# Mamba scan: the inflow of three steps in sixteen made by TensorE, and the last experts' first two Silu made of Exp and Ln

**Profiler page.** One profiled execution on the slowest core, in us unless ns is written; L12 is line 12 of the kernel. 1 busy time (PEld: TensorE's weight loads), 2 busy tenths in 40 slices (PEclk: granted clock), 3 DMA queues, 4 the chain that ended last, 5 costly groups with the idle time before them and its releaser, 6 DMA issues.

```text
span 1100.1 us, 11087 instructions
## 1 busy us (share of the span) xinstructions
PE 932.5 (85%) x2909; PEld 547.9 (50%) x2909; DVE 822.2 (75%) x1163; ACT 602.8 (55%) x1095; POOL 679.1 (62%) x469
## 2 busy tenths in 40 slices
PE   6869976688889957899999999987577787887997
PEld 3324432233337725688888888732223333335775
DVE  4895437999965568666666666587999999986755
ACT  5756675300356754455565555686444545545556
POOL 3030134699852133577777777619999999962773
PEclk9989998699999968899999999998788988897999
DMA  2000120000020004377666667302334334424251
GB/s 82 1 0 1 50 77 18 0 0 1 0 71 1 11 19 101 94 157 152 138 151 153 148 141 156 90 0 76 106 108 113 113 103 114 106 72 105 70 145 39
DMA packets 33449, 84.68 MB, mean 77 GB/s; under 512 B 4352, under 2 KB 14208, under 8 KB 29216
## 3 DMA queue, kind: packets, MB, share of 16 engines
q1 hardware_dynamic: 33408, 84.20, 30.5%
HBM read 82.22 MB, written 1.97 MB: 77 GB/s over the span
## 4 chain that ended last, share of the span: by engine, by line
PE 36%; DVE 16%; ACT 3%; issue 3%; POOL 1%; DVEq 0%; ACTq 0%; POOLq 0%
PE ps L630 35%; DVE y L3167 5%; DVE g L3167 5%; DVE tmp L2468 1%; DVE g L2468 1%; DVE rstd L2468 1%; ACT rstd L1440 1%; DVE ps L2468 1%; POOL g L2424 1%; ACT g L1440 1%; ACT ps L1440 1%; DVE normed L2468 0%; ACT sq L1440 0%; ACT parts L1440 0%; DVE g L3123 0%
## 5 line engine op out<-in xcount | busy, mean ns | idle before, releaser
L630 PE MATMUL ps<-parts 128*128 128x512 f32 x1704 | 416.5, 403 | 17.5 <-DVE g L2468 6.2
L630 PEld LDWEIGHTS ps<-parts 128*128 128x128 f32 x1704 | 321.6, 190 | 107.1 <-issue 18.3
L630 PE MATMUL ps<-g,arena 128*128 128x512 f32 (+2 forms) x408 | 191.2, 608 | 26.6 <-POOL g L2351 15.1
L1440 ACT ACTIVATE g<-ps 128x512 f32<-128x512 f32 (+1 forms) x216 | 127.3, 596 | 147.5 <-PE ps L630 143.1
L2302 POOL TENSOR_TENSOR parts<-g,parts 128x512 fp32r<-128x512 f32 x112 | 144.4, 1290 | 60.8 <-ACT parts L1440 57.9
L2468 DVE TENSOR_TENSOR ps<-g,ps 128x512 f32<-128x512 f32 x160 | 111.3, 695 | 94.5 <-PE ps L630 72.8
L1440 ACT ACTIVATE ps<-g,small 128x512 f32<-128x512 f32 x131 | 89.8, 688 | 98.3 <-DVE y L3167 52.9
L630 PEld LDWEIGHTS ps<-g,arena 128*128 128x128 f32 (+1 forms) x408 | 76.9, 197 | 133.1 <-issue 88.9
L1440 ACT ACTIVATE parts<-g 128x512 fp32r<-128x512 f32 (+3 forms) x243 | 125.9, 547 | 24.7 <-DVE g L2468 17.6
L2424 POOL TENSOR_TENSOR g<-g,arena 128x1024 f32<-128x1024 f32 x48 | 113.7, 2396 | 0.1
L2468 DVE TENSOR_TENSOR g<-ps,g 128x512 f32<-128x512 f32 (+1 forms) x140 | 98.9, 706 | 18.1 <-DVE ps L2468 3.3
(11 more groups left out here) (226 smaller groups left out, 1182.2 us busy)
## 6 DMA issues: line engine op xcount, KB each, us to landing
g<-coef_scratch SPq DMA_DIRECT2D x56, 512.0 KB, 6.2
arena<-bc_scratch SPq DMA_DIRECT2D x48, 256.0 KB, 3.3
g<-in_moe_dram SPq DMA_DIRECT2D x34, 192.0 KB, 4.7
g<-coef_scratch SPq DMA_DIRECT2D x24, 256.0 KB, 5.5
sq<-bc_scratch SPq DMA_DIRECT2D x24, 256.0 KB, 3.3
arena<-coef_scratch SPq DMA_DIRECT2D x24, 256.0 KB, 4.3
g<-bc_scratch SPq DMA_DIRECT2D x16, 256.0 KB, 3.3
g<-in_rope_dram SPq DMA_DIRECT2D x1, 2048.0 KB, 8.7
```

The source lines that it names most:

```text
L630: return nc.tensor.matmul(o, lhsT, rhs, start=start, stop=stop, **kw)
L1440: return nc.scalar.activation(o, i, func, **kw)
```

**Starting point.**

| what | value |
|---|---|
| device time, median of 3 runs | 1103.71 us (1103.08 to 1105.82) |
| the profiled execution | 1102.07 us, span 1100.1 us |
| PE busy | 932.5 us (85%) |
| DVE busy | 822.2 us (75%) |
| POOL busy | 679.1 us (62%) |
| ACT busy | 602.8 us (55%) |
| mean granted TensorE clock | 0.929 |

**Reference program.**

```python
# Mamba block
xc = conv(x_ssm) + conv_b;  x_act = silu(xc)
delta = softplus(x_act @ dt_proj_w.T + dt_proj_b)
B_p, C_p = split(x_act @ x_proj_w.T)
A = -exp(A_log)
def step(h, inp):                       # over the tokens
    u_i, d_i, B_i, C_i = inp
    h = exp(d_i[..., None] * A) * h + (d_i * u_i)[..., None] * B_i[:, None, :]
    return h, einsum('bdn,bn->bd', h, C_i)
y = (ys + x_act * D_param) * silu(z)
out = y @ out_proj_w.T
# experts of the last layer
comb = weights of the 4 best of 16 experts, from sigmoid(xf @ gate_w.T)
h = silu(einsum('td,eid->tei', xf, w1)) * einsum('td,eid->tei', xf, w3)
y = einsum('tei,edi,te->td', h, w2, comb)
z = silu(xf @ ws1.T) * (xf @ ws3.T) @ ws2.T
```

**Change tried.** Steps 8, 10 and 14 of each sixteen take their inflow from TensorE. The setup turns B and delta x u so that tokens lie on the partitions; ScalarE makes a diagonal matrix of B for such a step, and TensorE multiplies the turned delta x u by it, into the PSUM banks that held the decays, while ScalarE writes that step's decays to the SBUF home of the inflow. GpSimd takes the product with C in every odd step but the last (31 of 64, 24 before). The first two gates of the last experts are clipped by VectorE, put through Exp, Ln and Exp by ScalarE, and multiplied by the gate again; the order of the work of the last chunk is changed around them.

```diff
-BY_POOL = [s for s in range(STEPS) if s % 16 in (1, 3, 6, 8, 11, 13)]
+BY_POOL = [s for s in range(STEPS - 1) if s % 2 == 1]
+BY_PE = [s for s in range(STEPS) if s % 16 in (8, 10, 14)]
+B_ROWS = [s for s in range(STEPS) if s not in BY_PE]
...
# TensorE
+            def b_turned():
+                for c in range(CHUNKS):
+                    for a in range(TILES):
+                        at = 256 + (c * TILES + a) * 16
+                        last = mm(ps[:, 0, at:at + 16], bc_whole[:, c * N + a * P:c * N + (a + 1) * P], ident[0:96, 0:16])
+                last.then_inc(s["dut_bank"], 1)
+
+            def du_into(bank, c, half):
+
+                for a in (2 * half, 2 * half + 1):
+                    for i in range(2):
+                        at = (a % 2 * 2 + i) * P
+                        last = nc.tensor.transpose(ps[:, bank, at:at + P], g[:, 6 + i, c * N + a * P:c * N + (a + 1) * P],
+                                                   ident)
+                last.then_inc(s["dut_bank"], 1)
...
+            def du_turn(c, half):
+
+                pe.wait_ge(s["du_ready"], c + 1)
+                if c >= 2:
+                    pe.wait_ge(s["x_ready"], x_at(7) + c - 1)
+                if half:
+                    pe.wait_ge(s["x_parts"], turned_parts(c, 1))
+                du_into(4, c, half)
+
+            def inflow_by_pe(step):
+                c = step // 16
+                pe.wait_ge(s["x_parts"], diag_parts(step))
+                for i in range(2):
+                    pe.wait_ge(s["hs_done"], 2 * step + i - 2)
+                    for a in range(TILES):
+                        last = mm(flow(step, i)[:, a * P:(a + 1) * P], du_turned(c, a, i),
+                                  b_diag(step)[:, a * P:(a + 1) * P])
+                    last.then_inc(s["x_bank"], 1)
...
             for step in range(STEPS):
                 c, n = step // 16 - 1, step % 16
+                if step + 1 in BY_PE:
+                    inflow_by_pe(step + 1)
                 if step - 3 in BY_POOL:
                     sum_n(step - 3)
...
+                if step + 1 < STEPS and step + 1 not in BY_POOL:
+                    spread_c(step + 1)
...
-                    if n == 6:
+                    if n == 7:
                         post6_var(c)
...
-                if step + 1 < STEPS and step + 1 not in BY_POOL:
-                    spread_c(step + 1)
+                if c < 2 and n in (11, 15):
+                    du_turn(c + 2, n // 15)
...
             gate_up7(1)
-            pre7_var(3)
             coef_turned7(0)
             coef_turned7(1)
+            pre7_var(3)
             router7(3)
...
# ScalarE
+                    if step in BY_PE:
+                        act.wait_ge(s["hs_done"], 2 * step - 6)
+                    elif 2 * step + i >= 3:
...
+            def diag_of_b(step):
+                act.wait_ge(s["x_parts"], 1)
+                if by_pe(step) > 2:
+                    act.wait_ge(s["x_bank"], 2 * (by_pe(step) - 2))
+                for a in range(TILES):
+                    at = (step // 16 * TILES + a) * 16 + step % 16
+                    last = f(b_diag(step)[:, a * P:(a + 1) * P], ident, ACT.Copy, scale=b_by_token[:, at:at + 1])
+                last.then_inc(s["x_parts"], 1)
...
+            def sigmoid_of(n):
+
+                act.wait_ge(s["exp_clipped"], 2 * CHUNKS + n + 1)
+                chain(f(silu7(n), silu7(n), ACT.Exp, scale=-1.0))
+                chain.wait()
+                chain(f(silu7(n), silu7(n), ACT.Ln, bias=one))
+                chain.wait()
+                f(silu7(n), silu7(n), ACT.Exp, scale=-1.0).then_inc(s["sg_ready"], 1)
...
             input7_hi(2)
+            sigmoid_of(0)
             post6_square(3)
             post6_root(3)
             pre7_square(3)
-            pre7_root(3)
             coef_copied7(0)
             coef_copied7(1)
+            pre7_root(3)
+            sigmoid_of(1)
+            hidden_hi(0)
             sigmoid7(1)
             for n in range(len(TURNS7)):
-                silu(n)
-                if n:
+                if n >= 2:
+                    silu(n)
+                if n >= 2:
                     hidden_hi(n - 1)
...
# GpSimd
-                        if step + 4 < STEPS:
+                        if step + 4 in B_ROWS:
                             b_times_du(step + 4)
...
# VectorE
-                    ins = v.tensor_tensor_scan(states(step % 4)[:, i, :], decays(step, i), inflow(step)[:, i, :],
+                    if step in BY_PE:
+                        dve.wait_ge(s["x_bank"], 2 * by_pe(step) + i - 1)
+                    ins = v.tensor_tensor_scan(states(step % 4)[:, i, :], decays(step, i), flow(step, i),
...
+                if n < 2:
+                    chain(tt(silu7(n), silu7(n), ps[:, 4 if n == 0 else 7, :]))
+                    chain.wait()
...
+            def clip_gate7(n):
+
+                dve.wait_ge(s["g_bank"], TURN7 + n + 1)
+                v.tensor_scalar(silu7(n), ps[:, 4 if n == 0 else 7, :], -80.0, None, ALU.max).then_inc(s["exp_clipped"], 1)
...
             h_back7(2)
+            group_scores7(0)
             gate(CHUNKS - 1)
+            clip_gate7(0)
+            group_order7(0)
             clip7(2)
-            group_scores7(0)
-            group_order7(0)
             kept7(0)
+            chosen7(0)
             add_back6(3)
-            chosen7(0)
+            clip_gate7(1)
+            glu7(0)
             h_back7(3)
             clip7(3)
+            glu7(1)
```

More of the change, by code:

```diff
@@ L98 @@
 D_STEPS = (7, 11)
-BY_POOL = [s for s in range(STEPS) if s % 16 in (1, 3, 6, 8, 11, 13)]
+BY_POOL = [s for s in range(STEPS - 1) if s % 2 == 1]
+BY_PE = [s for s in range(STEPS) if s % 16 in (8, 10, 14)]
+B_ROWS = [s for s in range(STEPS) if s not in BY_PE]
+B_LOADED = 16 * len(B_ROWS) // 4
 LAYOUT = [
@@ L262, in sandwich @@
             comb_bank comb_ready sc_bank coef_ready ct_bank ct_ready g_bank u_bank sg_ready t_ready
-            hid_ready e_done rows_stored row_loaded0 row_loaded1 a_ready xs_bank xs_ready conv_ready
-            xa_ready z_bank z_ready dt_bank dt_ready dl_ready du_ready bc_bank bc_step dt_clipped bcp_ready b_copied
-            cb_bank da_ready db_ready hs_done hc_ready hc_pool c_loaded0 c_loaded1 sum_done carry_saved
+            hid_ready e_done rows_stored row_loaded0 row_loaded1 a_ready in_bank xs_ready conv_ready
+            za_ready dt_bank dt_ready dl_ready du_ready bc_bank bc_step exp_clipped bcp_ready b_copied
+            cb_bank da_ready db_ready hs_done hc_ready hc_pool c_loaded0 c_loaded1 sum_done carry_saved x_parts dut_bank x_bank
             x_hi_ready x_split gu_hi_ready gu_split d_hi_ready d_split hh_ready hl_ready sc_copied qr_ready
@@ L430, in decays, with flow, b_copy, du_turned @@
         def decays(step, i):
-            return ps[:, DA_BANKS[(2 * step + i) % 3], :]
+            return inflow(step)[:, i, :] if step in BY_PE else flow_bank(step, i)
+        def flow(step, i):
+            return flow_bank(step, i) if step in BY_PE else inflow(step)[:, i, :]
         def two_halves(home, k):
             return home[:, 2 * k * N:2 * (k + 1) * N].rearrange("p (i n) -> p i n", i=2)
-        def b_copy(step):
-            home = arena[0][:, 1792:3840] if step < 48 else g[:, 8, :]
-            return home[:, step % 4 * N:(step % 4 + 1) * N]
+        def b_copy(use):
+            return arena[0][:, 1792 + use % 4 * N:1792 + (use % 4 + 1) * N]
+        def du_turned(c, a, i):
+            at = c % 2 * 1024 + a * 2 * P + i * P
+            return g[:, 8, at:at + P]
+        def b_diag(step):
+            use = BY_PE.index(step) % 2
+            return arena[1][:, 3072 + use * N:3072 + (use + 1) * N]
+        b_by_token = arena[1][:, 128:384]
+        def flow_bank(step, i):
+            return ps[:, DA_BANKS[(2 * step + i) % 3], :]
         def inflow(step):
@@ L458, in by_dve, with by_pe, of_rows, turned_parts @@
             return step + 1 - by_pool(step)
+        def by_pe(step):
+            return sum(k <= step for k in BY_PE)
+        def of_rows(step):
+            return step + 1 - by_pe(step)
+        def turned_parts(c, part):
+            return 1 + part if c == 0 else 3 + 5 * (c - 1) + 3 + part
+        def diag_parts(step):
+            return 3 + 5 * (step // 16) + BY_PE.index(step) % 3 + 1
         block = ctx.enter_context(nc.Block())
@@ L516, in _ @@
                     for step in range(STEPS):
-                        k = step % 4
                         if step == 4:
@@ L524, in _ @@
                             sp.wait_ge(s["rows_stored"], 96)
[L525 to L532, removed]
+                        if step not in BY_PE:
+                            use = of_rows(step) - 1
+                            if use >= 4:
+                                sp.wait_ge(s["db_ready"], use - 3)
+                            sp.dma_start(b_copy(use), bc_dram[step % 16:step % 16 + 1, cols(step // 16)]
```

(86 more changed lines are left out.)

**Forecast.** The prediction took the scan's chain of waits to run through VectorE, with GpSimd hardly less busy. From 1103.7 us it took 6 for the scan and 3 for the end: 1094.7, predicted as 1095 us, range 1088 to 1106.

**Effect.** The kernel needs nearly the same time, 0.23% less.

The changed kernel takes 1102.08 us (median of 19 runs, 1098.69 to 1104.71) against 1103.87 us of the kernel before beside it. The ratio is 0.9977 (95% interval 0.9967 to 0.9986): 2.5 us less by the ratio, 1.8 by the two medians, where about 9 less were forecast. The ratio compares fast runs alone, which leaves out one run of the kernel before, of 2346.52 us.

The account below looks back on a forecast made before the run.

Parts of the forecast that it names:

- VectorE bounds the scan and loses 8.4 us of work: Scan: waits run through VectorE; 7 products with C at 1.2 us go to GpSimd, so at most 8.4 us less.
- GpSimd, with 50.4 us a chunk, stays just under VectorE: Scan: GpSimd gains 7 products, drops 12 inflows, 2.4 us each; 50.4 us a chunk against VectorE's 51 to 52.
- TensorE's price of 3.8 us a step with inflow: Scan: 12 steps of eight products at 3.8 us, with turns, less spreads, add 13 us a chunk to some 42.
- So I take 6 us of the 8.4: Scan: TensorE's 55 us a chunk exceeds VectorE's 51, so only 6 us of the possible 8.4 was counted.
- The end gives 3 us, TensorE's stand before the first Silu: After the scan: TensorE's 3.4 us wait for Silu and table load goes, with gates by Exp and Ln; minus 3 us.
- The strongest other way: Scan: in-order TensorE limits at 55 us a chunk; scan grows 8 us, end gives 3: 1109 us; slower had 0.10.

**Why the prediction was wrong about the scan and near about the end.**

The main cause of the small gain: the scan was to become 6 us shorter and became no shorter. With the scan's part of the change alone the kernel took 1.0006 of the time before (0.9990 to 1.0022), with the end's part alone 0.9984 (0.9971 to 0.9998); the whole, 0.9977, is the end's gain within the noise. In the scan VectorE waits for TensorE soon after each chunk border, 2.60, 3.19 and 3.20 us at step 8, because the inflow of that step stands in TensorE's queue behind a backlog. The backlog comes from the gate of the finished chunk, VectorE's product that reads the two banks of sums: until it is done, TensorE may not sum the new chunk. With the gate one step earlier and nothing else changed, the same kernel took 1092.91 us instead of 1102.08, and those waits were gone.

- **VectorE bounds the scan and loses 8.4 us of work: right.** Its product with C takes 1191 ns as before, its scan 1.26 us wherever the inputs lie, and the scan without VectorE's waits went from 212.3 to 203.7 us. With the early gate the waits fell from 15.7 to 6.0 us, and the scan's stage took 209.4 us where the kernel before took 216.7. GpSimd was as full as VectorE before (both 50.00 of 50 us from 780 to 830 us), so both had to lose work, and both did.
- **GpSimd, with 50.4 us a chunk, stays just under VectorE: level with it, as it came out.** VectorE never waits for it inside the changed scan. With the early gate a chunk took 50.3 us, and both were busy about alike, VectorE 49.6 and GpSimd 49.1 to 49.6 of 50 us.
- **TensorE's price of 3.8 us a step with inflow: too high by a factor of two.** The prediction took it from eight records of 1.92 us, run at a granted clock of 0.50 (998.5 to 1000.5 us), and counted two records to a product. Those eight are turns of a matrix, one record each; the same eight took 1.04 us in the changed kernel, at 1.00. An inflow does leave two records a product, but its 16 took 1.95 us, and four turns in the scan took 0.60 us. By these the added work is, as an estimate, 12 x 1.95 + 24 x 0.15 - 3, about 24 us, 6 a chunk and not 13. From 840 to 940 us the granted clock was 0.96 and 0.97 where it had been 0.88 and 0.90, and TensorE was busy 41.4 and 43.0 us of 50, not all of the time.
- **"So I take 6 us of the 8.4": this step failed.** It set the engines' totals per chunk against each other, 55 for TensorE and 51 for VectorE, and took off 2.4 us. No run shows the 6 us, which were the author's estimate: with the scan's part alone the scan took 216.2 us where the kernel before took 216.7, with the early gate as well 209.4. By totals TensorE had room, with the early gate too (42.87 of 50). What decided is where the work stands. In the 4.86 us in front of the gate TensorE has nothing that it may do; then it works off the sums of five steps, two spreads and the output projection, in order, 13.0 us without a gap. The kernel before had such a backlog too (idle 4.61, 2.45 and 2.55 us at its borders), but what VectorE needed out of it was a spread of C for its product (that of 0.38 us at 842.97 ends where the wait of 1.94 us does), and its waits there summed to 3.5 us over three borders. The change put an inflow there. The waits at step 8 and those for ScalarE right behind them (0.80 us each) make 11.4 us, 7.9 more than those 3.5; with 1.56 us for a transfer in ScalarE's queue and 1.7 us more at the last spread the 8.6 us saved are used up.
- **The end gives 3 us, TensorE's stand before the first Silu: the size near (2.5 us), the way only in part.** The stage from the last step to the end of the span fell from 115.5 to 113.0 us, was 113.0 to 113.1 in each trace of a changed kernel with that part, and 115.5 with the scan's part alone. The stand of 3.43 us in front of the third turn of the experts is gone, and the table load, still 1.28 us, runs beside TensorE's work. But other waits came, as one of 1.58 us for VectorE 12 us later, so that TensorE idles only 1.5 us less over the stage (15.5 to 14.0 us). The other 1.0 us is less busy time, at a granted clock of 0.96 for 0.93, which the prediction had not counted. That the sum came out near 3 is partly luck.
- **The strongest other way (TensorE, in order, holds back sums, spreads and inflows as the limit of the scan; 1109 us) had part of the mechanism.** TensorE does hold back the inflow, but at three places and not as the limit of every chunk, and it cost about what the change saved, not 8 us more.

TensorE's order was the program's here: the 16 records of step 8 need nothing of the sums ahead of them, and yet run behind them, at 847.23, when the half scan that frees their second bank had ended at about 843.6 and ScalarE had made the diagonal matrices by 843.4.

What remains open: how the 8 to 9 us that the early gate gives divide between the 3.5 us that TensorE idles less at a border (1.37 for 4.86) and the higher granted clock (1.00 for 0.96 and 0.97 from 840 to 940 us). No run separates the two, nor the Exp and Ln of the end from its new order.

**What to carry to other kernels.**

An engine with a free fifth of its time (TensorE before: busy 40.70 and 38.98 of 50 us) is not free everywhere: before work that another engine needs soon is given to it, read its timeline at the place where it is to go, and look for an idle stretch right ahead of it: here one of 4.86 us was followed by 13.0 us of backlog. Moving what ends the idle stretch can be worth more than moving the work. Here one product of VectorE made one step earlier gave 9.2 us by the medians (7.9 by the ratios), and TensorE's first inflow two steps later, with the gate where it was, 3.8 us (2.5). And a rebalancing of shares changes which waits matter, so orders that were of no account in the old kernel (1.0002 for the same early gate there) should be tried again in the new one.

**What the runs showed of the hardware.**

After the idle 4.86 us in front of the gate, TensorE's first four records of sums took 3.78 us, at a granted clock of 0.50 (834.2 to 838.0 us); the same four later took 1.88 us, at 1.00 (840 to 845 us). With the gate one step earlier the idle stretch was 1.37 us and the first four took 1.98 us, at 1.00 (832 to 834 us): 3.5 us less idle and 1.8 us less for the same work. The length of the stretch alone doesn't settle it: in the kernel before, 4.61 us were followed by 3.78 us for these four (clock 0.50), 2.45 us by 1.98 (1.00), and 2.55 us by 3.18 (0.60). From 840 to 940 us the granted clock was 0.96 and 0.97 in the changed kernel and 1.00 with the early gate. In these two windows it was 0.95 to 1.00 in every kernel with inflows on TensorE, and 0.85 to 0.90 in every one without. The mean record of the sums in the row "tmp,const" (750 to 930 us) took 670 ns for 701 before.

Cutting a product into narrow ones cost TensorE almost nothing: the eight f32 products of 128 columns of an inflow (16 records) took 1.95 us, two products of 512 columns, as many columns in all, 1.88 us (4 records), both at a granted clock of 1.00. An f32 product left two records in these traces and an f32 turn one (four turns in the scan: 4 records, 0.60 us).
